# One shared unit moved from in front of the routed experts to behind them, with a shorter router

## The edit

One shared unit goes from the front to the back (six A, two L), and the router's work is put on earlier steps. The logits of the first 512 tokens are computed in step 3 and the others in steps 11, 13 and 15, in place of all in steps 15 and 16. The choice of experts works on logits less their maximum, with fewer VectorE operations, ahead of the softmax. The counting of tokens sums groups of 2, 4 and 8 tiles on VectorE and needs 7 matmuls in place of 18. Counting moves from step 23 to 19, the places from 27 to 23, the shares from 28 to 24 and the copy ahead of the second scatter from 42 to 38. The routed sums are added in the last four steps of the last unit, not behind it.

```diff
-TAIL = 1
+TAIL = 2
...
-        pe.wait_ge(hand.lo_done, NC)
+
+        pe.wait_ge(hand.lo_done, c + 1)
...
+    LOGITS = (3, 11, 13, 15)
...
+            if k in LOGITS:
+                hand.logits(pe, LOGITS.index(k))
...
-            if k == 2:
+            if k == 1:
                 hand.rows(pe, 3)
-            if k in (9, 11, 13):
-                hand.turn(pe, (k - 7) // 2)
-            if k in (15, 16):
-                hand.logits(pe, 2 * k - 30)
-                hand.logits(pe, 2 * k - 29)
-            if k == 23:
+            if k in (8, 10, 12):
+                hand.turn(pe, (k - 6) // 2)
+            if k == 19:
                 count_tokens()
...
-            nc.tensor.matmul(total, g.ones[:], taken[:, 0, 0:ROUTED], start=False, stop=False)
-            for t in range(NT):
-                to = NT + 1 if t else NT
-                ins = nc.tensor.matmul(ranks[:, t + 1:to, :], g.ones[:],
-                                       taken[:, t:t + 1, 0:ROUTED].broadcast_to([P, to - t - 1, ROUTED]),
-                                       start=False, stop=(t == NT - 1))
+            by2 = ranks[:, 0:NT, :].rearrange("p (a b) e -> p a b e", b=2)
+            nc.tensor.matmul(by2[:, :, 1, :], g.ones[:], taken[:].rearrange("p (a b) e -> p a b e", b=2)[:, :, 0, 0:ROUTED],
+                             start=False, stop=False)
+            for part, n in ((of2, 2), (of4, 4), (of8, 8)):
+                to = ranks[:, 0:NT, :].rearrange("p (a b c) e -> p a b c e", b=2, c=n)[:, :, 1]
+                left = part.rearrange("p (a b) e -> p a b e", b=2)[:, :, 0, :]
+                nc.tensor.matmul(to, g.ones[:], left.unsqueeze(2).broadcast_to([P, NT // n // 2, n, ROUTED]),
+                                 start=False, stop=(n == 8))
+            for i in range(2):
+                ins = nc.tensor.matmul(total, g.ones[:], of8[:, i, :], start=(i == 0), stop=(i == 1))
...
-            if k in (10, 12, 14):
-                hand.high_columns(act, (k - 8) // 2)
+            if k in (9, 11, 13):
+                hand.high_columns(act, (k - 7) // 2)
...
+            if k == LOGITS[-1]:
+                take_logits()
...
+            if u == END + 1:
+                if f == LAG:
+                    add_shared(END, HEAD)
+                    dve.drain()
+                elif f > LAG:
+                    add_routed(f - LAG - 1)
...
+                hand.residual(dve, 3)
             if k == 3:
-                hand.residual(dve, 3)
+                hand.moments(dve, 3)
             if k == 4:
-                hand.moments(dve, 3)
+                hand.variance(dve, TPC, NT)
             if k == 5:
-                hand.variance(dve, TPC, NT)
-            if k == 6:
                 hand.root_guess(dve, TPC, NT)
                 hand.root_steps(dve, TPC, NT, 1)
+            if k == 6:
+                hand.root_steps(dve, TPC, NT, 2)
             if k == 7:
-                hand.root_steps(dve, TPC, NT, 2)
+                hand.normalise(dve, 1)
             if k == 8:
-                hand.normalise(dve, 1)
-            if k == 9:
                 hand.normalise(dve, 2)
-            if k == 11:
+            if k == 10:
                 hand.normalise(dve, 3)
-            if k in (10, 12, 14):
-                hand.low_columns(dve, (k - 8) // 2)
+            if k in (9, 11, 13):
+                hand.low_columns(dve, (k - 7) // 2)
+            if k == LOGITS[-1]:
+                below_best()
+            if k == 16:
+                best()
             if k == 17:
-                softmax_max()
-            if k == 19:
-                softmax_norm()
+                second()
+            if k == 18:
+                taken_sums()
             if k == 20:
-                best(0)
-            if k == 21:
-                best(1)
-            if k == 24:
                 units_each()
                 units_spared()
-            if k == 25:
+            if k == 21:
                 units_small()
                 units_up_to()
-            if k == 26:
+            if k == 22:
                 first_places()
-            if k == 27:
+            if k == 23:
                 places()
-            if k == 28:
+            if k == 24:
+                softmax()
                 shares()
-            if k == 29:
+            if k == 25:
                 unit_experts()
-            if k == 42:
+            if k == 38:
...
+        def take_logits():
             dve.wait_ge(hand.logit_pe, NC)
-            nc.vector.memset(probs[:, :, ROUTED:8], -1.0)
             nc.vector.tensor_copy(probs[:, :, 0:ROUTED], hand.logits_of[:, :, 0:ROUTED])
             dve.drain()
             nc.vector.tensor_tensor(probs[:, :, 0:ROUTED], hand.logits_of[:, :, 8:8 + ROUTED], probs[:, :, 0:ROUTED],
                                     ALU.add)
+
+        def below_best():
+
             dve.drain()
             nc.vector.reduce_max(row[:], probs[:, :, 0:ROUTED], AX.X)
             dve.drain()
-            nc.vector.tensor_tensor(probs[:, :, 0:ROUTED], probs[:, :, 0:ROUTED], wide(row[:]), ALU.subtract
+            nc.vector.tensor_tensor(probs[:, :, 0:ROUTED], probs[:, :, 0:ROUTED], wide(row[:]), ALU.subtract)
...
+        def number_of_first(k, value, level):
+
+
+            nc.vector.scalar_tensor_tensor(pos[:, :, 0:ROUTED], value, level, by_number, ALU.is_ge, ALU.mult)
+            dve.drain()
+            nc.vector.tensor_reduce(row[:], pos[:, :, 0:ROUTED], AX.X, ALU.min)
+            dve.drain()
+            nc.vector.tensor_tensor(chosen[k], by_number, wide(row[:]), ALU.is_equal)
+            dve.drain()
+
+        def best():
+
+            dve.wait_ge(consts, CONSTS)
+            dve.drain()
+            number_of_first(0, probs[:, :, 0:ROUTED], 0.0)
+            nc.vector.scalar_tensor_tensor(past[:, :, 0:ROUTED], chosen[0], -3e38, probs[:, :, 0:ROUTED],
+                                           ALU.mult, ALU.add)
+
+        def second():
+
+            dve.drain()
+            nc.vector.tensor_reduce(probs[:, :, ROUTED], past[:, :, 0:ROUTED], AX.X, ALU.max)
+            dve.drain()
+            nc.vector.tensor_tensor(past[:, :, 0:ROUTED], past[:, :, 0:ROUTED], wide(probs[:, :, ROUTED]), ALU.subtract
                                     ).then_inc(max_done, 1)
-
-        def softmax_norm():
-
-            valid = probs[:, :, 0:ROUTED]
+            dve.drain()
+            number_of_first(1, past[:, :, 0:ROUTED], 0.0)
+            nc.vector.tensor_tensor(taken[:, :, 0:ROUTED], chosen[0], chosen[1], ALU.add)
+
+        def taken_sums():
+
+            few = taken[:, :, 0:ROUTED]
+            for to in (of2, of4, of8):
+                dve.drain()
+                two = few.rearrange("p (a b) e -> p a b e", b=2)
+                ins = nc.vector.tensor_tensor(to, two[:, :, 0, :], two[:, :, 1, :], ALU.add)
+                few = to
+            ins.then_inc(taken_done, 1)
...
-        for c in range(NC):
-            add_routed(c)
         dve.drain()
-        add_shared(END, HEAD)
+        add_shared(END + 1, HEAD + 1)
```

More of the change, by code:

```diff
@@ L1445, in handover @@
     stats = g.tiny("stats", [P, NT, 6])
-    logits_of = high[:, 3, 0:NT * 16].rearrange("p (t e) -> p t e", e=16)
+    logits_of = low[:, 3, UW:UW + NT * 16].rearrange("p (t e) -> p t e", e=16)
     hand = g.hand = Store()
@@ L1590, in experts @@
     (gate_pe, up_pe, act_done, hid_done, hi_done, lo_done, down_pe, y_added, y_rows_done,
-     x_cols_pe, x_hi_done, x_lo_done, stored, scattered, meta_done, added) = g.semaphores(
+     x_cols_pe, x_hi_done, x_lo_done, scattered, meta_done, added) = g.semaphores(
         "gate_pe", "up_pe", "act_done", "hid_done", "hid_hi_done", "hid_lo_done", "down_pe", "y_added",
-        "y_rows_done", "x_cols_pe", "x_hi_done", "x_lo_done", "stored", "scattered",
+        "y_rows_done", "x_cols_pe", "x_hi_done", "x_lo_done", "scattered",
         "meta_done", "added")
@@ L1612, in experts @@
     of_place, share_of = (tiny(n, [P, 4, TPU]) for n in ("of_place", "share_of"))
+    numbers = tiny("numbers", [P, 8])
     probs, taken, pos, past = (tiny(n, [P, NT, 8]) for n in ("probs", "taken", "pos", "past"))
@@ L1619, in experts @@
     chosen = [chosen_both[:, k, :, 0:ROUTED] for k in range(2)]
+    by_number = numbers[:, 0:ROUTED].unsqueeze(1).broadcast_to([P, NT, ROUTED])
     top, spot, is_first, weight, part = (tiny(n, [P, 2, NT]) for n in ("top", "spot", "is_first", "weight", "part"))
+    of2, of4, of8 = (flat(pos[:])[:, i * ROUTED:(i + NT // n) * ROUTED].rearrange("p (t e) -> p t e", e=ROUTED)
+                     for i, n in ((0, 2), (NT // 2, 4), (NT * 3 // 4, 8)))
     up_to = tiny("up_to", [P, ROUTED, ROUTED])
@@ L1623, in experts @@
     count = tiny("count", [P, 8], I32)
-    numbers = tiny("numbers", [P, 8])
     unit_no = tiny("unit_no", [P, 2, SLOT_UNITS])
@@ L1857, in step @@
                 act.sem_inc(y_rows_done, HEAD)
-            if k == 18:
+            if k == 19:
                 act.wait_ge(max_done, 1)
@@ L1928, in step @@
```

(52 more changed lines are left out.)

## The computation

```python
out = swiglu(flat, shared_gate, shared_up, shared_down)          # DFF = 1024
logits = flat @ router_w.T                                       # 7 routed experts
probs = softmax(logits)
top_vals, top_idx = top_k(probs, 2)
top_vals = top_vals / (top_vals.sum(-1) + 1e-09)
combine = sum(one_hot(top_idx, 7) * top_vals[..., None], axis=1)
for e in range(7):
    routed = routed + combine[:, e:e + 1] * swiglu(flat, w[e])
x = x + tanh(g_ffn) * (out + routed)
```

## Where the time went without the edit

| | before |
|---|---|
| median of 3 runs | 1260.37 us (1256.46 to 1262.2) |
| the profiled execution's own time | 1258.77 us |
| its span | 1257.0 us |
| TensorE (PE) busy | 1210.9 us (96%) |
| VectorE (DVE) busy | 882.4 us (70%) |
| ScalarE (ACT) busy | 684.1 us (54%) |
| GpSimd (POOL) busy | 250.9 us (20%) |
| mean granted TensorE clock | 0.979 of full speed |

### Its profile

One profiled execution on the slowest core, in us unless ns is written; L12 is line 12 of the kernel. 1 busy time (PEld: TensorE's weight loads), 2 busy tenths in 40 slices (PEclk: granted clock), 3 DMA queues, 4 the chain that ended last, 5 costly groups with the idle time before them and its releaser, 6 DMA issues.

```text
span 1257.0 us, 19975 instructions
## 1 busy us (share of the span) xinstructions
PE 1210.9 (96%) x7275; PEld 1064.8 (85%) x7275; DVE 882.4 (70%) x1643; ACT 684.1 (54%) x1105; POOL 250.9 (20%) x244
## 2 busy tenths in 40 slices
PE   5999999999999999999999999998999999999996
PEld 3788778887877887788778799998999999999996
DVE  6587754767876566687567783645878888887884
ACT  5676633337665343666453232334767777776772
POOL 3531024400000441000036300064112112112121
PEclk8999989999999999999999997998999999999999
DMA  4200058000001000000121000044677777877764
GB/s 137 93 1 1 1 106 155 1 1 1 1 1 35 1 1 1 1 1 1 68 71 64 1 1 1 1 152 168 200 216 226 234 229 227 238 224 236 239 175 143
DMA packets 61998, 114.75 MB, mean 91 GB/s; under 512 B 5709, under 2 KB 39886, under 8 KB 61902
## 3 DMA queue, kind: packets, MB, share of 16 engines
q1 hardware_dynamic: 53758, 104.26, 27.1%
q0 software_dynamic: 7008, 9.21, 4.0%
q10 hardware_dynamic: 1136, 0.02, 0.0%
HBM read 95.02 MB, written 18.45 MB: 90 GB/s over the span
## 4 chain that ended last, share of the span: by engine, by line
PE 80%; DVE 7%; ACT 5%; issue 3%; DMA 2%; POOL 2%; DVEq 1%; SPq 0%; POOLq 0%; ACTq 0%
PE quad L108 25%; PE quad L109 24%; PE quad L110 24%; POOL expert_in L2182 1%; DVE ring_lo L1115 1%; PE quad L851 1%; ACT E L977 1%; PE quad L867 1%; ACT E L983 1%; DVE racc L1125 1%; ACT ring_hi L972 1%; PE quad L1702 1%; DMA x_rows<-in_x 1%; DMA routed<-y_rows,target 1%; DMA routed_here<-routed 1%
## 5 line engine op out<-in xcount | busy, mean ns | idle before, releaser
L1852 ACT ACTIVATE act_g<-quad 128x256 f32<-128x256 f32 x216 | 83.0, 385 | 177.0 <-PE quad L110 174.9
L1920 DVE TENSOR_TENSOR hid<-act_g,quad 128x256 f32<-128x256 f32 x216 | 90.6, 420 | 88.8 <-PE quad L110 84.7
L108 PE MATMUL quad<-h_hi,a_hi 128*128 128x256 f32 x480 | 139.9, 291 | 5.8 <-DVE a_lo L1368 5.4
L109 PE MATMUL quad<-h_hi,a_lo 128*128 128x256 f32 x480 | 138.0, 288 | 0.0
L110 PE MATMUL quad<-h_lo,a_hi 128*128 128x256 f32 x480 | 137.8, 287 | 0.0
L108 PE MATMUL quad<-ring_hi,v_hi 128*128 128x512 f32 (+1 forms) x312 | 126.6, 406 | 4.4 <-DVE ring_lo L1115 3.3
L2175 POOL DMA_INDIRECT routed<-y_rows,target x38 | 64.8, 1704 | 310.3 <-ACT y_rows L1835 305.4
L1115 DVE TENSOR_TENSOR ring_lo<-E,ring_hi 128x512 fp32r<-128x512 f32 (+1 forms) x156 | 108.2, 733 | 26.0 <-ACT ring_hi L972 25.7
L108 PE MATMUL quad<-h_hi,k_hi 128*128 128x512 f32 (+1 forms) x312 | 124.4, 399 | 0.7 <-DVE mx L1095 0.7
L977 ACT ACTIVATE E<-E,neg_max,key_rstd 128x2048 f32<-128x2048 f32 (+1 forms) x39 | 81.9, 2100 | 78.5 <-DVE neg_max L1104 78.5
L109 PE MATMUL quad<-ring_hi,v_lo 128*128 128x512 f32 (+1 forms) x312 | 123.5, 396 | 0.0
(11 more groups left out here) (287 smaller groups left out, 3346.6 us busy)
## 6 DMA issues: line engine op xcount, KB each, us to landing
w_raw<-in_w SPq DMA_DIRECT2D x138, 512.0 KB, 4.7
expert_in<-zeros SPq DMA_DIRECT2D x2, 2451.0 KB, 25.6
ex_rows<-expert_in SPq DMA_DIRECT2D x16, 258.0 KB, 4.7
racc<-rinv SPq DMA_DIRECT2D x12, 256.0 KB, 3.8
a_raw<-in_w SPq DMA_DIRECT2D x6, 512.0 KB, 4.7
x_rows<-in_x SPq DMA_DIRECT2D x4, 512.0 KB, 9.2
routed<-zeros SPq DMA_DIRECT2D x2, 1024.0 KB, 18.2
routed_here<-routed SPq DMA_DIRECT2D x4, 512.0 KB, 5.5
```

Source lines behind the costliest of these rows:

```text
L108: nc.tensor.matmul(dst, w_hi, m_hi, start=start, stop=False)
L109: nc.tensor.matmul(dst, w_lo, m_hi, start=False, stop=False)
L1852: nc.scalar.activation(act_g[:, k % HIDDEN], gates[:, k % 2, :], ACT.Silu).then_inc(act_done, 1)
L1920: nc.vector.tensor_tensor(hid[:, k % HIDDEN], act_g[:, k % HIDDEN], gates[:, 2 + k % 2, :], ALU.mult).then_inc(hid_done, 1)
```

## Timing with the edit

About level: a run takes 0.48% less time than it did.

| | before | changed |
|---|---|---|
| median | 1260.37 us | 1255.03 us (1253.05 to 1255.54, 5 runs) |
| ratio to before, 95% interval | | 0.9952 (0.9936 to 0.9967) |
| the profiled execution's own time | 1258.77 us | 1253.05 us |
| its span | 1257.0 us | 1251.0 us |
| mean granted TensorE clock | 0.979 | 0.983 |

The account below looks back on a forecast made before the run. TensorE was taken to bound the feed-forward part. The terms -8.5 (logit clock), -2 (counting), +8.8 (wait for the scatter) and -4.3 (end) summed to -6, giving 1254.4 us, range 1248 to 1261.

Parts of the forecast that it names:

- The clock at the logits: 764 to 797 us, 64 narrow logit matmuls at clock 0.74: four groups of 16 between wide ones keep 2.4 GHz, -8.5 us.
- Counting: Counting matmuls in the front: 16 of the 18 take 3.57 us, seven need about 1.6, so -2 us.
- The wait for the first routed rows: First routed unit's transposes: scatter starts near 823.7, transposes at 851, TensorE arrives near 838 and stands 13 us: +8.8 us.
- this standing would cost clock again: Slower side: narrow groups or 13 us of standing cost clock, 8.5 us not recovered: about 1264 us; slower by over 0.5%: 0.09.
- The end: Kernel's end: sums added in the last unit, last addition directly follows TensorE at about 1248.3 instead of 1252.61: -4.3 us.
- One reason given for this step: At the end: the four sums go into a unit that starts after the sums have come back.

## Afterwards

### Why the prediction was right

It said 1254.4 us, and 1255.03 was measured. Each step in turn, with what it was expected to add or take in microseconds:

- **The main cause of the outcome.** The change is two changes that work against each other. With the earlier and shorter routing alone (seven shared units in front, one behind, the sums added behind the last step), the kernel took 1246.0 us, 1.1% under before. With the unit moved alone, and the sums added in the last unit, it took 1269.2 us, 0.7% over. Moving the unit costs 8 us on either routing by the ratios to before (9 us by the medians). The first routed rows hang on a chain of steps and on the second scatter, whose rows come some 26 us after its start. A unit less in front takes 17 us of cover from that chain, and its steps were moved up by only four. TensorE stands for 12.0 us where it stood for 4.2 before, and not at all with seven units in front and the new routing. So 14 us of gain become 5 to 6.
- **The clock at the logits (said: -8.5).** The prediction was that the narrow logit matmuls, spread in groups of 16 between wide ones, would no longer halve the clock. Right. The 8.5 us lost between 766 and 784 us are gone. With all 64 put into one step and nothing else changed, the clock fell to 0.57 over 16 us and the kernel took 1260.5 us, 5.5 more: without the spreading the whole gain over before is gone. By the Trainium skill, "TensorE: Matmul & The Clock Gate", Part 1, the clock has two levels, 1.2 and 2.4 GHz, and how busy TensorE has been recently decides between them. The trace agrees on the levels: the same narrow matmuls start 0.21 us apart at half clock before and 0.11 us apart in the changed kernel. It does not agree on busyness as the profile counts it: TensorE was busy for all 18.00 us from 766 to 784 while the clock averaged 0.53.
- **Counting (said: -2).** Seven counting matmuls in place of 18 gave 2.5 us, and a wait of 0.6 us ahead of them went too; the term had set seven against 16 of the 18. In the front as a whole this and the clock came to 9.9 us where 10.5 were said, mostly because TensorE waits 1.0 us longer for a product there.
- **The wait for the first routed rows (said: 13 us of standing, +8.8).** It was 12.0 us, +7.8. The second scatter started at 823.5 us where 823.7 was said; its rows were there 26.5 us later, not 27.3. With the copy ahead of it put back by four steps, TensorE stood for 19.7 us: 7.7 us more for a start 8.6 us later. The prediction feared that this standing would cost clock again, and it did: the clock is 0.54 over the 5 us behind it. But before had half clock behind its own stop, so the first routed unit took 19.9 us against 20.3; with seven units in front and no standing it took 17.4.
- **The end (said: -4.3).** The four additions of the routed sums, moved into the last unit, were to let the last addition follow TensorE directly. They did, but the term was too small: -5.6. The last addition alone came 4.6 us earlier. The term left out the last store: 3.6 us lie between the last addition's end and the span's end before, 2.6 now. Before, that store was issued at 1253.4 us, while the transfers of earlier stores were still under way; now the earlier ones went out during the last unit. With the additions put back behind the last step the end took 3.9 us more. One reason given for this step was wrong without effect: the sums were to be back before the last unit starts. The last of them was issued at 1227.4 us and landed 7.0 us later, within that unit, but the first addition is at 1238.7.
- **What was missing.** In each of six rounds of routed units TensorE stops for 1.8 us for a low part of the weights, and half clock follows some of these stops. The routed stretch became 3.3 us longer, of which about 3 is half clock behind two more of the six. It was no term of the sum. The larger gain at the end, 1.3 us, the wait shorter by 1.0, the first routed unit shorter by 0.4 and an attention part shorter by 0.7 made up for it. So the total is closer than its terms, and that is luck.

### What to carry to other kernels

Work that is moved from in front of a dependent stage to behind it is worth moving only if the chain that feeds the stage is shorter than the cover that is left; here the chain won four steps of time and lost eight steps of cover. Of the four steps between, 8.6 us, 7.8 became a standing TensorE. A change that bundles a shortening with a move should be taken apart and each timed alone: the better kernel was one of the halves. Put narrow matmuls between wide ones, not in one row.

### What the runs showed of the hardware that was not expected

With all 64 logit matmuls in one step the profile calls TensorE fully busy (16.00 of 16.00 us) while these narrow matmuls of 8 and 16 columns bring its clock from 1.00 to half; busy time by the profile does not keep the clock. Sixteen of them in 1.8 us, between wide matmuls, left it at 1.00. How long the half clock lasts differs: 8.5 us were lost before, 5.1 with the unit moved alone and the same logit steps, and 6.9 with all logits in one step.

A stop of only 1.8 us is sometimes followed by half clock, at 1.5 us each, and sometimes not: two times in six before, six in six with the copy ahead of the second scatter put back to step 42. The Trainium skill, "TensorE: Matmul & The Clock Gate", Part 1, says that the monitor behind the clock runs free of the kernel's start, which would let equal stops fall differently. The changed kernel and the same with its sums added behind the last step, equal to 0.01 us ahead of one such stop, went on with a short stretch and a long one. And at the long wait for the routed rows, from 838.0 us in both, the clock had fallen to 0.50 by 841 to 842 us in the first and was still 1.00 in the second. Both agree with what the Trainium skill says there; two traces of one program with the same four long stretches do not show it. In the kernels traced, the half clock behind these stops moves the time by up to 6 us (routed stretches of 316.4 to 322.4 us), more than the change does.
